# Expert blocks that scatter their results to token order by indirect DMA

**Profiler page.** How to read it: one execution, slowest core, us unless ns; L and a number is a source line. 1 busy time by engine, 2 the same in 40 slices (tenths; PEclk the granted TensorE clock), 3 DMA queues, 4 the chain that set the end, 5 groups by cost and what they waited for, 6 DMA issues and landing times. The chain is left out here.

```text
span 1341.2 us, 67180 instructions; the slowest of 8 cores (1314.3 to 1341.2 us)
## 1 busy us (share of the span) xinstructions
PE 1025.5 (76%) x27736; PEld 963.1 (72%) x27736; DVE 970.4 (72%) x5403; ACT 690.9 (52%) x3653; POOL 177.7 (13%) x377
## 2 busy tenths in 40 slices
PE   4577766478888899997999999999998226965720
PEld 3477646467777789997999999999998225965610
DVE  6588875478976678887888888888888775543434
ACT  4488865366654455554555555555555214543300
POOL 5244400000000000000000000000000304432173
PEclk9799996689999999998999999999999558998855
DMA  8300000213320000000000000000000206399710
GB/s 177 75 7 7 6 2 2 61 56 97 97 76 4 3 4 5 5 4 4 4 5 5 4 5 4 5 5 4 5 4 4 65 0 149 77 45 36 39 53 23
DMA packets 48378, 41.49 MB, mean 31 GB/s; under 512 B 5501, under 2 KB 41350, under 8 KB 48012
## 3 DMA queue, kind: packets, MB, share of 16 engines
q1 hardware_dynamic: 45117, 31.25, 9.0%
q0 software_dynamic: 2944, 5.82, 7.4%
HBM read 31.60 MB, written 5.45 MB: 28 GB/s over the span
## 5 line engine op out<-in xcount | busy, mean ns | idle before, releaser
L779 PE MATMUL zX<-hist,room 128*128 128x64 f16 x5376 | 241.0, 195 | 55.9 <-DVE hist L986 41.6
L779 PEld LDWEIGHTS zX<-hist,room 128*128 128x128 f16 x5376 | 190.6, 98 | 83.2 <-DVE hist L986 77.2
L779 PE MATMUL zY<-hist,room 128*128 128x64 f16 x5376 | 233.1, 194 | 0.3 <-issue 0.3
L779 PEld LDWEIGHTS zY<-hist,room 128*128 128x128 f16 x5376 | 190.1, 99 | 0.4 <-issue 0.4
L779 PE MATMUL zZ<-hist,w 128*128 128x64 f16 x3720 | 147.5, 193 | 0.0
L779 PEld LDWEIGHTS zZ<-hist,w 128*128 128x128 f16 x3720 | 132.7, 98 | 0.0
L779 PE MATMUL zX<-room 128*128 128x64 f16 x2772 | 120.8, 194 | 9.3 <-issue 9.3
L779 PE MATMUL zY<-room 128*128 128x64 f16 x2772 | 120.7, 194 | 3.9 <-issue 3.9
L779 PE MATMUL zZ<-RHS,bw 128*128 128x64 f16 x620 | 119.7, 193 | 2.9 <-DVE hist L995 2.9
L995 DVE TENSOR_TENSOR hist<-state,hist 128x64 f16<-128x64 f32 x599 | 112.9, 219 | 0.4
L899 ACT ACTIVATE tcZ<-state 128x64 f32<-128x64 f32 x155 | 39.8, 257 | 129.8 <-DVE state L978 129.8
(11 more groups left out here) (293 smaller groups left out, 2993.7 us busy)
## 6 DMA issues: line engine op xcount, KB each, us to landing
stage<-in_L_ffn_W SPq DMA_DIRECT2D x32, 512.0 KB, 4.5
yrows<-work SPq DMA_DIRECT2D x60, 64.0 KB
own<-x SPq DMA_DIRECT2D x115, 4.0 KB
room<-in_rows SPq DMA_DIRECT2D x2, 800.0 KB
room<-in_rows SPq DMA_DIRECT2D x4, 384.0 KB
stage<-in_L_attn_W SPq DMA_DIRECT2D x2, 512.0 KB, 6.9
stage<-in_L_attn_U SPq DMA_DIRECT2D x1, 1024.0 KB, 10.8
work<-zrows,tokens POOLq DMA_INDIRECT x60
```

What stands on the lines that cost most here:

```text
L779: return pe.matmul(out, weights, moving, start=start, stop=stop, skip_group_check=True)
```

**Starting point.**

| what | value |
|---|---|
| median of 3 executions | 1348.89 us (1345.34 to 1355.31) |
| the profiled execution's own time | 1343.04 us |
| span of its slowest core (core 1) | 1341.2 us |
| spans of the 8 cores | 1314.3 to 1341.2 us |
| TensorE / VectorE / ScalarE / GpSimd busy | 76% / 72% / 52% / 13% |
| share of the chain that ended last: DMA / TensorE / VectorE / GpSimd | 8% / 6% / 3% / 2% |
| yrows stores, first and last issue | 1121.6 and 1275.1 us |
| yrows gathers, first and last start | 1277.4 and 1316.5 us |

**Reference program.**

```python
x = inp.reshape(-1, d)
gw = _topk_gate(x @ wg_group, GK, G)                 # 2 of 4 groups
z = _layernorm(x, ln_g, ln_b)
for g in range(G):
    iw = _topk_gate(z @ wg_inner[g], EK, E)          # 2 of 8 experts in each group
    moe = jnp.zeros_like(z)
    for e in range(E):
        h = jax.nn.relu(z @ W1[g, e] + b1[g, e])
        moe = moe + iw[:, e:e + 1] * (h @ W2[g, e] + b2[g, e])
    y = _layernorm(z + moe, gln_g[g], gln_b[g])
    out = out + gw[:, g:g + 1] * y
return out.reshape(b, t, d) + inp
```

**Change tried.** Each block's result is written by an indirect DMA of GpSimd to row 4 x token + pick of yrows, and SyncE loads each tile with one plain DMA once all 60 have landed. The list made by TensorE holds the pair's number (shifted around zero so that f16 holds it exactly and 0 stays free) in place of the token's; VectorE turns it into places and tokens. An empty row gets a row of its own behind the real ones, 3680 + 128 b + p, to write to, and the token number that follows from it, (row >> 2) & 1023, to read.

```diff
+    MID = N * PICKS // 2
-    yrows = nc.dram_tensor("yrows", [NBLK * P, P], F32, kind="Internal").ap()
+    yrows = nc.dram_tensor("yrows", [N * PICKS + NBLK * P, P], F32, kind="Internal").ap()
...
@@ sync
-                sp.wait_ge(evicted[b // NEXP], b % NEXP + 1)
-                sp.dma_start(yrows[b * P:(b + 1) * P, :], yb[:, b % RING, :]).then_inc(y_out[b % RING], 16)
             assert k == NCH - FIRST_CHUNKS
+            for k in range(RING):
+                sp.wait_ge(y_out[k], 16 * len(range(k, NBLK, RING)))
+            for i in range(NT):
+                n = rows(i)
+                sp.dma_start(yg[0:n, i, :, :].rearrange("p q d -> p (q d)"),
+                             yrows[i * P * PICKS:(i * P + n) * PICKS, :].rearrange("(p q) d -> p (q d)", q=PICKS))\
+                    .then_inc(yg_in[i], 16)
@@ gpsimd
+            pool.iota(sloti[:, :], pattern=[[P * PICKS, NT], [1, PICKS]], base=0, channel_multiplier=PICKS)\
+                .then_inc(consts, 1)
+            pool.iota(dumpi, pattern=[[P, NBW]], base=N * PICKS, channel_multiplier=1).then_inc(consts, 1)
...
-            for b in range(NBLK):
+
+            def gather(b):
                 if b >= RING:
                     pool.wait_ge(zg_turned, b - RING + 1)
                 nc.gpsimd.indirect_dma_start(out=zg[:, b % RING, :, :].rearrange("p k d -> p (k d)"), out_offset=None,
...
-            def gather(i):
-                n = rows(i)
-                for q in range(PICKS):
-                    nc.gpsimd.indirect_dma_start(out=yg[0:n, i, q, :], out_offset=None, in_=yrows[:, :],
-                                                 in_offset=bass.IndirectOffsetOnAxis(ap=pos[0:n, i, q:q + 1], axis=0))\
-                        .then_inc(yg_in[i], 16)
+            def scatter(b):
+                pool.wait_ge(evicted[b // NEXP], b % NEXP + 1)
+                nc.gpsimd.indirect_dma_start(out=yrows[:, :], in_=yb[:, b % RING, :], in_offset=None,
+                                             out_offset=bass.IndirectOffsetOnAxis(ap=places[:, b:b + 1], axis=0))\
+                    .then_inc(y_out[b % RING], 16)
+
+            for b in range(RING):
+                gather(b)
+            for b in range(NBLK):
+                if b + RING < NBLK:
+                    gather(b + RING)
+                scatter(b)
...
-            for k in range(RING):
-                pool.wait_ge(y_out[k], 16 * len(range(k, NBLK, RING)))
-            for i in range(NT):
-                gather(i)
-                if i % 2 and i >= 5:
-                    last_roots(i - 5, i - 3)
-            last_roots(NT - 4, NT - 2)
-            last_roots(NT - 2, NT)
+            for i in range(0, NT, 2):
+                last_roots(i, i + 2)
@@ vector
-                        ins = nc.vector.tensor_scalar(rowhot[:, k, :], iotar[:, :], rowf[:, k:k + 1], tokid[:, i:i + 1],
+                        ins = nc.vector.tensor_scalar(rowhot[:, k, :], iotar[:, :], rowf[:, k:k + 1], slotv[:, k:k + 1],
                                                       ALU.is_equal, ALU.mult)
...
             dve.wait_ge(listed, 1)
-            nc.vector.tensor_copy(tokens[:, :], pT[:, 0:NBW]).then_inc(tokens_done, 1)
+            nc.vector.tensor_scalar(placef[:, 0, :], pT[:, 0:NBW], 0.0, None, ALU.is_equal)
+            nc.vector.tensor_scalar(placef[:, 1, :], pT[:, 0:NBW], 0.0, float(-MID), ALU.is_gt, ALU.add).then_inc(place_done, 1)
+            dve.wait_ge(place_done, 1)
+            nc.vector.tensor_tensor(placef[:, 2, :], pT[:, 0:NBW], placef[:, 1, :], ALU.subtract)
+            nc.vector.scalar_tensor_tensor(out=placef[:, 3, :], in0=dump[:, :], scalar=float(-MID), in1=placef[:, 0, :],
+                                           op0=ALU.add, op1=ALU.mult).then_inc(place_done, 1)
+            dve.wait_ge(place_done, 2)
+            nc.vector.tensor_tensor(places[:, :], placef[:, 2, :], placef[:, 3, :], ALU.add).then_inc(place_done, 1)
+            dve.wait_ge(place_done, 3)
+            nc.vector.tensor_scalar(tokens[:, :], places[:, :], 2, NTOK - 1, ALU.logical_shift_right, ALU.bitwise_and)\
+                .then_inc(tokens_done, 1)
...
             def blend(i):
-                dve.wait_ge(yg_in[i], 16 * PICKS)
+                dve.wait_ge(yg_in[i], 16)
...
             for i in range(NT):
                 blend(i)
-                if i % 2 and i >= 5:
-                    close(i - 5)
-                    close(i - 4)
-            for i in range(NT - 4, NT):
+                if i % 2 and i >= 3:
+                    close(i - 3)
+                    close(i - 2)
+            for i in range(NT - 2, NT):
                 close(i)
```

More of the change, by code:

```diff
@@ L1140, in mixture @@
     TERMS = ((0, 0), (1, 0), (0, 1))
-    assert 0 < LAST <= P and NT % NH == 0 and NBLK <= NBW and HC * P == FH == 512
+    assert 0 < LAST <= P and NT % NH == 0 and NBLK <= NBW and NTOK & (NTOK - 1) == 0 and HC * P == FH == 512
     zrows = nc.dram_tensor("zrows", [NTOK, 2 * P], F16, kind="Internal").ap()
-    yrows = nc.dram_tensor("yrows", [NBLK * P, P], F32, kind="Internal").ap()
+    yrows = nc.dram_tensor("yrows", [N * PICKS + NBLK * P, P], F32, kind="Internal").ap()
     with ExitStack() as ctx:
@@ L1211, in mixture @@
         tokens = sb("tokens", [P, NBW], U32)
+        places = sb("places", [P, NBW], U32)
+        placef = sb("placef", [P, 4, NBW])
+        dump = sb("dump", [P, NBW])
+        slot = sb("slot", [P, 2, NT * PICKS])
+        slotv = sb("slotv", [P, NT * PICKS])
+        sloti = sb("sloti", [P, NT * PICKS], I32)
         iota8 = sb("iota8", [P, Q, E])
@@ L1215, in mixture @@
         iotai = turns[:, Q * E:Q * E + P].bitcast(I32)
+        dumpi = turns[:, Q * E + P:Q * E + P + NBW].bitcast(I32)
         iotar = sb("iotar", [P, P], F16)
@@ L1304, in mixture @@
         tokens_done = sem("tokens_done")
+        place_done = sem("place_done")
         edges = sem("edges")
@@ L1615, in _ @@
                 if h == 0:
-                    act.wait_ge(consts, 6)
+                    act.wait_ge(consts, 8)
                 act.wait_ge(logits, h + 1)
@@ L1733, in _ @@
                     .then_inc(zlow_done, 1)
-            dve.wait_ge(consts, 6)
+            dve.wait_ge(consts, 8)
             nc.vector.tensor_copy(iota8[:, :, :], iotaq)
@@ L1738, in _ @@
             nc.vector.tensor_copy(iotab16[:, :], iotai[:, 0:NBW])
+            nc.vector.tensor_copy(slot[:, 0, :], sloti[:, :])
+            nc.vector.tensor_copy(dump[:, :], dumpi)
             nc.vector.tensor_copy(tokid[:, :], tokii[:, :]).then_inc(iota_done, 1)
             dve.wait_ge(iota_done, 1)
+            nc.vector.tensor_scalar(slot[:, 1, :], slot[:, 0, :], float(MID), None, ALU.is_ge)
             nc.vector.tensor_scalar(valid[:, :], tokid[:, NT - 1:NT], float(N), None, ALU.is_lt).then_inc(iota_done, 1)
@@ L1744, in _ @@
                 .then_inc(iota_done, 1)
+            dve.wait_ge(iota_done, 3)
+            nc.vector.scalar_tensor_tensor(out=slotv[:, :], in0=slot[:, 0, :], scalar=float(-MID), in1=slot[:, 1, :],
+                                           op0=ALU.add, op1=ALU.add).then_inc(iota_done, 1)
             dve.wait_ge(squares, 9)
@@ L1862, in _ @@
             for h in range(NH):
+                if h == 0:
+                    dve.wait_ge(iota_done, 4)
                 a, b = h * HT * PICKS, (h + 1) * HT * PICKS
```

**Outcome.** The edit cost 2.4% of the run time.

The changed kernel takes 1382.09 us (median of 3 executions, 1381.53 to 1383.22) against 1348.89 us before: a ratio of 1.024, 95% interval 1.018 to 1.030. It is slower, by 1.8 to 3.0%. The forecast was 1373 us, with a range of 1340 to 1402 us. In some executions the cores of one half of the chip (0 to 3 or 4 to 7) ran longer at a lower granted clock; a reading that would suffer from it is taken from the other half.

The account below looks back on a forecast made before the run. The prediction took a wait loop through GpSimd's queue to bound all blocks at 3.5 us each. Blocks +57, tail -30 and places +1 gave +28 on 1348.9 us, shaded to +24: 1373 us, range 1340 to 1402 us.

Parts of the forecast that it names:

- the late blocks: Blocks after about 1178 us: bound by gathers reading one row, 3.6 us each; spreading the reads should lift that limit.
- the loop at 7.0 us: GpSimd's order: eviction 0.5, scatter 1.21, gather 1.21, landing 2.3, iteration 1.75 us; 3.5 us a block for all 60.
- one iteration and an eviction: Two terms of the wait loop over two blocks: TensorE's iteration, 1.75 us, and the eviction, estimated at 0.5 us.
- The last eviction: End of the 60 blocks: 59 x 3.5 us plus some 5 us moves it from 1275 to about 1332 us, +57.
- The tail: After the last eviction: 32 gathers, 39 us, go; 36 to 40 us remain of 66, about -28, perhaps -32 us.
- Preparing the places: Added work of preparing the rows' places: about 1 us more.
- the loop need not close in every block: Reduction of the summed forecast, from +28 to +24 us, for blocks in which the wait loop does not bind.
- The 5 us for gathers delayed by weight loads: In the blocks: some 5 us added to the last eviction's time where weight loads delay a gather.
- The opposite case: Gathers land early, only GpSimd's 2.42 us a block binds; blocks end near 1266, time about 1312 us; faster by over 1%: 0.17.

**Why the forecast came out right, and where its terms were off.**

The main cause of the slower kernel is the order of GpSimd's queue. The gather of block b+5 was put behind the scatter of block b, which waits until block b has been evicted (copied out of TensorE's accumulator), and TensorE needs that gather at the head of iteration b+2. That closes a loop over two blocks, and all 60 blocks run at its pace: 3.77 us each on the slowest core, against 2.60 us before, 1274.8 to 1343.8 us for the last eviction, +69 us. A wait for that eviction put in front of the gather, in a kernel without any scatter, cost 75 us (1294.7 to 1369.8 us). Issuing each scatter one block later, with the same transfers, took 50 us off on cores 0 to 3 (about 1363 to 1314 us), and 25 us off the kernel as a whole (1383.5 to 1358.6 us), because cores 4 to 7 gained less.

The forecast had this loop, and the direction and the size came out of it. That its sum fitted so well is in part luck, as the list shows.

- The forecast said that the late blocks had been bound by gathers in which all empty rows read one row, 3.6 us each, and that the change would lift this. Right: the transfers' share fell from 79% to 11%, and a kernel with the spread reads alone took 1294.7 us against 1344.3 us. The changed kernel gets none of the 50 us between them, as the loop's time for a block is no shorter than the old limit in the late blocks and twice TensorE's 1.75 us in the early ones.
- It put the loop at 7.0 us, 3.5 us a block. Cores 0 and 1 ran at 3.43 and 3.48 us a block, so the sum held there, but by luck: two of its terms were wrong and cancelled. The gather's own 0.97 us was counted twice. Here is the chain of the changed kernel on core 0, start, length, what:
```profile
1209.91 0.05 issue
1209.95 0.23 PE bank L1552
...
1211.17 0.61 ACT work L1661
...
1211.80 0.04 DVE work L1939
1211.83 0.57 issue
1212.41 0.29 DVE work L1946
1212.70 0.27 issue
1212.96 0.99 POOL yrows L1450
1213.95 0.30 issue
1214.26 2.55 DMA work<-zrows,tokens
```
  The row of a landing starts with the gather's instruction, so gather and landing together are 2.55 to 2.6 us in most turns (2.82 and 3.24 us in two others), where the forecast added 1.21 and 2.3 to 3.5 us. Most of the missing 0.9 us is in the other term: from the turn on TensorE to the start of the scatter it is 1212.96 - 1209.95 = 3.01 us, where the forecast had one iteration and an eviction, 1.75 + 0.5 = 2.25 us. This chain runs through ScalarE's relu (L1661) and VectorE's low part (L1939) of the block two further on, behind which VectorE's eviction (L1946) stands in its own order. With the scatter, 1.30 us for a forecast 1.21, the loop is 3.01 + 1.30 + 2.55 + 0.05 = 6.9 us. On the end of the gather's instruction there is a rule in the Trainium skill (Perfetto Trace Analysis, "DMA Instruction — SWDGE (GPSIMD)"): the recorded end is the moment at which the last descriptor has been generated, and not the end of the data's move. The trace agrees: the instruction takes 0.97 us, and its data land 1.6 us after that.
- The last eviction was forecast at 1332 us and came at 1343.8 us on the slowest core, though at 1323.3 us on core 0. This is the term that was too small: 59 blocks at 3.5 us and 5 us more, where core 6 took 3.77 us a block. TensorE's granted clock was not among the terms. Windows of the changed kernel, 1200 to 1225 us, first core 0, then core 6:
```profile
1200.00:1225.00 25.00, 13.83 (x220) 12.63 (x218) 6.22 (x14) 6.78 (x14) 14.15 (x15) 0.98 0.14 41
...
1200.00:1225.00 25.00, 15.96 (x213) 15.04 (x211) 6.04 (x14) 6.24 (x14) 12.16 (x13) 0.85 0.11 33
```
  TensorE idles for 9 to 11 of 25 us in either, and on core 6 its clock fell to the lower level, 1.2 GHz, for part of the time. Here is the down product's row from the chain of core 6, and then the same 12 matmuls in the kernel before, in a stretch with a granted clock of 1.00:
```profile
1199.07 1.29 PE bank L1585 x12
```
```profile
1151.04 0.67 PE bank L1567 x12
```
  A longer iteration lengthens the loop. The Trainium skill has those two speeds (TensorE: Matmul & The Clock Gate, "Back-to-back issue gap"): from its formulas for a matmul by itself, one of 128 columns would start every 107 ns at the lower level and every 56 ns at the upper, an estimate with which the rows agree (1.29 and 0.67 us for twelve). The clock is not shown to be all of the difference between 3.77 and 3.43 us a block: from 1250 to 1275 us core 6 had a granted clock of 1.00, and its turn from 1252.05 us still took 7.25 us, with 1.55 us between the start of the down product and its eviction. What that time is was not settled.
- The tail was forecast to fall from 66 us to 36 to 40 us. It fell to 36.6 us on the slowest core and 37.6 us on core 0. This step held: the 32 gathers of 1.21 us are gone, and VectorE's 2.7 us a tile sets the pace.
- Two small terms do not show. Preparing the places was put at 1 us, but the first eviction started at 1121.1 us against 1121.3 us before. And 4 us were taken off because the loop need not close in every block, but the mean of core 6, 3.77 us a block, lies above the 3.63 us a block of the turn seen in its chain (7.25 us for two). The 5 us for gathers delayed by weight loads were measured in no run by themselves.
- The opposite case, in which only GpSimd's 2.42 us a block would bind and the kernel take 1312 us, is what a delay of the scatters by one or two turns brings about on cores 0 to 3: 2.58 to 2.65 us a block on core 0 and 1300 to 1316 us but for two cores of one execution. The kernels as a whole took 1358.6 us with one turn and 1364.1 us with two, more than the kernel before beside them (1342.3 and 1344.3 us), because the slowest of cores 4 to 7 took 1343.7 us or more in every execution.

In sum, +69.0 us in the blocks and -29.8 us in the tail made +39.2 us between the slowest cores of the two profiles, +33 us between the medians; the forecast had +57, -30 and +1 us.

**What to carry to other kernels.**

When work moves to a queue that also feeds the pipeline, go through the order of that queue with the waits: an instruction that waits for the end of the pipeline, put ahead of one that its head needs, turns a ring of four buffers into a lead of two. Add the terms of such a loop and divide by the blocks it spans before counting what the engines save; here the blocks took 69 us longer although transfers and tail had been relieved. What opens the loop is order: issue the feeding transfer ahead of the one that drains, and let the draining one lag a turn.

Order does not make the moved work free, though. With the loop open, a gather and a scatter kept GpSimd for 2.56 us a block, and the evictions came every 2.58 us; with plain stores by SyncE, gathers from yrows at the end as before, and the same spread reads they came every 1.69 us. Over 59 blocks that is 53 us, more than the 30 us that the tail gave back: cores 0 to 3 took 1300.6 to 1308.9 us the one way and 1271.5 to 1279.0 us the other. Of all the kernels here the fastest one has no scatter at all.

An indirect gather whose padding entries all name one row is worth a look in any kernel: spreading them was worth 50 us here in a kernel that changed nothing else in its blocks.

**What the runs showed of the hardware that was not expected.**

A gather of 128 rows of 512 bytes in which most entries name the same row takes the transfer engines far longer than one of distinct rows: about 3.2 us of all 16 engines with up to four in flight, against 0.2 us. With the gathers 5 us apart it was about 1 us of the engines (25.3% of 110 us for 23 gathers and 24 scatters, the scatters taken at 0.2 us), and 3.7 to 5.8 us from start to landing, against mostly 2.4 to 2.6 us. The number of bytes is the same, so the time of such a gather also depends on how many of them run at once; by what mechanism, no run here shows.

Four of the eight cores can keep another pace in one and the same program: with the scatters delayed by two turns, cores 0 to 3 took 1300.6 to 1308.9 us and cores 4 to 7 took 1331.7 to 1343.7 us, with a mean granted clock of 0.918 to 0.924 against 0.905 to 0.910 and, on core 7, with gaps of 0.6 us in the mean and up to 1.6 us before TensorE's matmuls in which it waited for nothing that the profile shows. With plain stores and spread reads it was 1271.5 to 1279.0 us against 1286.4 to 1308.4 us. No run here isolates the cause.
